# First query product between the key products, a third PSUM bank for gated products, and the low-rank down product on four column groups

## The chip, the cores and the metric

One core of a Trainium2 chip runs the whole program in one launch. The metric is the device time of that launch in microseconds, lower is better; each time given is the median of several runs. The engines are PE (TensorE, matrix products; its weight loads are shown apart as PEld), DVE (VectorE), ACT (ScalarE), POOL (GpSimd) and SP (SyncE, which mostly issues DMAs).

## What is computed

A block of a perceiver for 64 tokens of width 512 with a context of 6272 rows. In short:

```python
# 1. cross attention: 32 query heads in 8 groups of 4, head width 128, softmax over 6272 keys
q = layernorm(x) @ Wq + bq;  k, v = split(ctx @ Wkv + bkv)
x = x + softmax(q k^T / sqrt(128)) v @ Wo + bo
# 2. a block of 4-bit coded weights (table of 16 values, one scale for 64 inputs) with rank-16 parts
z = layernorm(x)
lin(z, W, A, B) = z @ W^T + (z @ A^T) @ B^T
a = (lin_q(z) + lin_k(z) + lin_v(z)) / 3;   y = z + lin_o(a)
h = silu(lin_g(y)) * lin_u(y)               # width 1792
x = x + y + lin_d(h)                        # lin_d: 1792 -> 512, A_down [16,1792], B_down [512,16]
# 3. base product plus decoded experts through a real Fourier matrix
x = x + z @ W_base^T + b_base + 0.5 * fourier(sum of masked low-rank products)
```

## The kernel before

**Attention (nearly all of the span).** The context is cut into seven chunks of 896 rows, kept transposed as four slabs of 128 features (`KT` = 4). For each chunk and each of 8 key heads PE runs `block_work`: scores of the head, the output product of the head before (`prev_values`), for each even head the values of two heads (`values`), the keys of the next head (`project_keys`), and the transposes of the probabilities (`turn_probs`). Most products are three matmuls on a high and a low part of each factor (`split_matmuls`, L73 to L75); ACT writes the high part and DVE the low one. Beside this POOL, ACT and DVE expand the coded weights, one tile of 128x512 for each of the 56 blocks, and SP writes each to `expanded_weights` in device memory; two more (`EXTRA`) are expanded after the attention into `extra_tiles`.

**Start.** SP and ACT issue the first loads: `x` and the identity matrix `ident` (both on the semaphore `x_in`), the four slabs of the first chunk (`ctx_raw`), the first pieces of `Wkv` and `Wq`. DVE waits for `x_in` at 32, which takes both loads (L1465), makes the layer norm; PE turns `xhat` (L875), DVE copies it to `xt`. ACT rounds `wkv` piece 0 and the four slabs, DVE subtracts for the low parts (`split_first`, L1393). PE then runs the keys of the first head (L879 to L882: for each slab k, halves c = 0 and 1, three matmuls each), then `query_product(0)` (L677, 16 matmul records) and `query_turn(0)` (L687). Between the two ACT copies the product out (`query_out(0)`, L1112). DVE adds the bias and splits the query (`finish_query(0)`, L1381 to L1389), and the first scores wait for that (`q_split`). ACT's order there is: table load for Exp, wait for the bias vectors, the two halves of the keys, `query_out(0)`, `round_wkv(1)`, then four `lines` of the first coded tile. DVE's order: two halves of the keys, `finish_query(0)`, `split_wkv(1)`. Later queries (1 to 7) are made during the first two blocks. SP issues `load_wq(h)` for h of 2 and more only when product h - 2 is done (`q_psum`).

**End.** After attention come the output projection, the coded block and the base product. Weights of this part go through a ring of 22 slots, two tiles (2 x 256 KB) each, loaded by SP in the order of use (`load_slot`). After slot 34 SP issues `scales_of(NB + 1)`, which waits until POOL has finished expanding the first extra tile (`scaled`, L548), and only then slots 35 to 45. The gated part has three pairs and a shorter last step (`GU_PAIRS` = 3, `GU_STEPS` = 4). A pair takes four slots (slots 26 to 29, 30 to 33, 34 to 37), the last step slots 38 and 39, the down product slots 40 to 45. A pair is 16 matmul records of 512 columns and 8 for the low rank, into one PSUM bank of `GU_BANKS` = (5, 6) in turn (p_t and p_o in the trace). ACT takes exp of the gate, DVE does 1 + e, the reciprocal, and two products (L1558 to L1568, the last sets `h_ready`); PE transposes the result (`turn_gated`, L958) and DVE copies it to `ht` (`gated_t`, `h_t`). The order on PE is pair 0, pair 1, turn 0, pair 2, turn 1, last step, turn 2, down slots 40 to 42, turn 3, slots 43 to 45. Pair 2 uses the bank of pair 0. Then `low_down` (L1002): 14 products of 64 columns, 28 matmul records, all into PSUM rows 0 to 15; the two extra tiles (L1023); DVE copies the 16 rows to `e_small`, and `add_low_rank` multiplies by `lb_d` (L801, p_ot). Then the layer norm of the sum (`sum_rows`, L1340), the products with `z2t` and the store.

```python
for c in range(GU_PAIRS):
    gated_pair(c)                 # c >= 2: waits for h_ready of pair c - 2
    if c >= 1:
        turn_gated(c - 1)
gated_last()
turn_gated(GU_PAIRS - 1)
```

Of the kernel before, what the change touches and what calls it, by code (L numbers as in the profile page):

```python
# [18 lines left out]
HID = 512  # L19
KT = HID // P  # L20
# [108 lines left out]
def whole(nc, ctx_t, x, wq, bq, wkv, bk, bv, codes, scales, weights, wo, bo, lora_a, lora_a_down, lora_b, lora_b_down,  # L129
# [4 lines left out]
    with ExitStack() as st:  # L134
# [104 lines left out]
        def place_in_turn(place, tensors):  # L239
# [20 lines left out]
        bb_sb, lb_d, w_four, z2t = place_in_turn("probs", (  # L260
            ("bb_sb", row), ("lb_d", [RANK, HID]), ("w_four", row), ("z2t", turned_rows)))
# [7 lines left out]
        GU_BANKS = (5, 6)  # L269
# [4 lines left out]
        x_in, vecs_in, coef_in = sem("x_in"), sem("vecs_in"), sem("coef_in")  # L274
# [21 lines left out]
        late = [(lb_d[:], lora_b_down)]  # L296
# [57 lines left out]
        def _(sp):  # L354
# [58 lines left out]
            sp.dma_start(ident[:], ident_in).then_inc(x_in, 16)  # L413
# [76 lines left out]
            for slot in range(WB + 6, SLOTS):  # L490
                load_slot(slot)
                if slot == WB + 12:
                    scales_of(NB + 1)
            for dst, src in late:
                sp.dma_start(dst, src).then_inc(late_in, 16)
# [8 lines left out]
        def _(pool):  # L504
# [121 lines left out]
            chunk(NCH - 1, 0, True)  # L626
            last_line(NB)
# [7 lines left out]
        def _(pe):  # L635
# [236 lines left out]

            pe.wait_ge(xhat_ready, 1)
# [5 lines left out]
            for k in range(KT):  # L879
                pe.wait_ge(first_split, k + 1)  # L880
                for c in range(2):
                    project_keys(k_bank(NKV - 1, c), 0, 0, c, k)  # L882
            query_product(0)
            query_turn(0)
# [77 lines left out]
            def gated_pair(c):  # L962

                bank = pb[GU_BANKS[c % 2]]
                if c == 0:
                    pe.wait_ge(gated_in, 16 * len(gateds))
                if c >= 2:
                    pe.wait_ge(step("h_ready"), c - 1)
# [10 lines left out]
            def gated_last():  # L979

                bank = pb[GU_BANKS[GU_PAIRS % 2]]
                pe.wait_ge(step("h_ready"), GU_PAIRS - 1)
# [16 lines left out]
            def low_down(first, last):  # L999

                for t in range(first, last):
                    m = nc.tensor.matmul(pb[RANK_BANK][0:RANK, 0:TOK], lad[:, t], ht[:, t], start=(t == 0),  # L1002
                                         stop=(t == FT - 1))
                return m

            for c in range(GU_PAIRS):
                gated_pair(c)
                if c >= 1:
                    turn_gated(c - 1)
            gated_last()  # L1010
            turn_gated(GU_PAIRS - 1)
            for n in range((FT - EXTRA) // 2):
                pe.wait_ge(step("h_t"), n // 2 + 1)
                stream(down_psum, [ht[:, 2 * n + j] for j in range(2)], n == 0)
                if n == 2:
                    turn_gated(GU_PAIRS)
# [10 lines left out]
            add_low_rank(down_psum, e_small[:, 3], lb_d[:]).then_inc(step("d_psum"), 1)  # L1027
# [21 lines left out]
        def _(act):  # L1049
# [136 lines left out]
            nc.scalar.activation(alpha[:, 3, 0:1], ident[:, 0:1], ACT.Exp)  # L1186
# [3 lines left out]
            query_out(0)  # L1190
            round_wkv(1)
            act.wait_ge(offsets_ready, 1)
# [18 lines left out]
            nc.scalar.activation(w_four[:], pb[DOWN_BANK][:, 0:TW // 2], ACT.Copy, scale=0.5).then_inc(step("folded_out"), 1)  # L1211
            lines(NB + 1)
            load_table(ACT.Exp, 1)
            for c in range(GU_STEPS):
# [4 lines left out]
                nc.scalar.activation(gate[:, c % 2, 0, 0:w], pb[GU_BANKS[c % 2]][:, 0:w], ACT.Exp,  # L1219
# [7 lines left out]
        def _(dve):  # L1227
# [237 lines left out]
            dve.wait_ge(x_in, 32)  # L1465
# [13 lines left out]
            for k in range(KT):  # L1479
                split_first(k)  # L1480
            dve.wait_ge(vecs_in, 48)
            for c in range(2):
                split_keys(c, k_bank(NKV - 1, c), 0, c)
            finish_query(0)
            split_wkv(1)
# [67 lines left out]
            for c in range(GU_STEPS):  # L1553

                bank = pb[GU_BANKS[c % 2]]
# [21 lines left out]
            nc.vector.tensor_copy(e_small[:, 3], pb[RANK_BANK][0:RANK, 0:TOK]).then_inc(step("e_d"), 1)  # L1577
# [99 lines left out]
```

## Time and profile before

| what | us |
|---|---|
| median of 3 runs | 1048.53 (1047.41, 1048.53, 1054.11) |
| the profiled execution | 1053.61 |
| its span, first to last instruction | 1051.7 |
| PE busy | 1017.2 (97% of the span) |
| DVE busy | 756.2 |
| ACT busy | 589.9 |
| POOL busy | 474.4 |
| data moved | 98.80 MB, mean 94 GB/s |
| mean granted PE clock | 0.997 |

The span is that of one execution under the profiler. A row of a timeline gives start, duration, engine, line, operation, output<-input, count, and in brackets how long the engine was idle before and what ended the idle time. One matrix product of full-precision numbers shows as two or more matmul records.

### The profile page before, as it was taken

What the parts mean: (1) busy time and instruction counts of PE and PEld (TensorE: products, weight loads), DVE (VectorE), ACT (ScalarE), POOL (GpSimd) and SP (SyncE); (2) the same over time, 40 slices, a digit from 0 to 9 for tenths busy, and PEclk for the clock granted to TensorE, in tenths of its full rate; (3) what the DMA queues carried; (4) which work ended last, traced back from release to release, by engine and by line L of the source; (5) the groups of instructions that cost most, each with busy time, mean ns of one, the idle gap of its engine ahead of it and who ended that gap; (6) DMA issues with size and microseconds to landing.
All of it is one profiled execution on the core that took longest, in us unless ns stands there. A gap on an engine that the chain in (4) does not pass through costs nothing.

```text
span 1051.7 us, 19647 instructions
## 1 busy us (share of the span) xinstructions
PE 1017.2 (97%) x7067; PEld 934.9 (89%) x7067; DVE 756.2 (72%) x1676; ACT 589.9 (56%) x1249; POOL 474.4 (45%) x636
## 2 busy tenths in 40 slices
PE   5989999999999999999999999999999999999988
PEld 4879889989999999999999999999999999999644
DVE  4566777768777787668777687777876778766664
ACT  4355565546655666556755566555665556655420
POOL 2334544454535554444544545445544445444330
PEclk9999999999999999999999999999999999999999
DMA  7851121222212122122211222211212215344966
GB/s 255 259 161 45 59 64 41 69 71 67 64 46 64 62 75 61 44 73 59 68 59 56 70 63 64 63 55 57 74 59 66 60 41 175 109 151 121 299 216 196
DMA packets 73440, 98.80 MB, mean 94 GB/s; under 512 B 8640, under 2 KB 42448, under 8 KB 73344
## 3 DMA queue, kind: packets, MB, share of 16 engines
q1 hardware_dynamic: 72352, 96.02, 29.6%
q10 hardware_dynamic: 896, 1.51, 0.4%
q8 instruction: 56, 0.92, 0.3%
q14 instruction: 40, 0.33, 0.1%
q0 software_dynamic: 96, 0.02, 0.0%
HBM read 82.71 MB, written 14.81 MB: 93 GB/s over the span
## 4 chain that ended last, share of the span: by engine, by line
PE 85%; DVE 5%; DMA 4%; POOL 2%; ACT 2%; issue 1%; POOLq 0%; SPq 0%; DVEq 0%
PE p_kv L73 18%; PE p_kv L74 18%; PE p_kv L75 18%; PE p_t L667 7%; PE p_o L73 4%; PE p_o L74 4%; PE p_o L75 4%; PE p_s L73 2%; PE p_s L74 2%; PE p_s L75 2%; PE p_s L750 2%; DMA expanded_weights<-slots 1%; DMA ctx_st<-in_ctx_t 1%; DVE slots L1279 1%; PE p_o L677 1%; PE p_ot L655 1%
## 5 line engine op out<-in xcount | busy, mean ns | idle before, releaser
L522 POOL TENSOR_SCALAR slots<-code 128x512 f32<-128x512 bf16 x232 | 154.6, 666 | 229.1 <-DVE slots L1283 158.3
L1279 DVE TENSOR_TENSOR slots<-slots 128x512 f32<-128x512 f32 x232 | 175.9, 758 | 3.0 <-POOL slots L522 1.2
L542 POOL TENSOR_TENSOR slots<-slots 128x512 f32<-128x512 f32 x58 | 75.8, 1306 | 205.7 <-DVE slots L1279 205.7
L1088 ACT ACTIVATE slots<-code,drop_and_offsets 128x512 f32<-128x512 bf16 x232 | 148.4, 714 | 30.7 <-POOL slots L542 30.7
L1232 DVE TENSOR_TENSOR v_lo<-p_kv,v_hi 128x256 fp32r<-128x256 f32 x196 | 83.2, 424 | 109.4 <-ACT v_hi L1053 108.5
L1234 DVE SCALAR_TENSOR_TENSOR k_lo<-p_kv,bk_sb,k_hi 128x448 fp32r<-128x448 f32 x112 | 76.3, 682 | 106.1 <-ACT k_hi L1053 105.2
L1244 DVE TENSOR_TENSOR pt_lo<-p_t,pt_hi 128x512 fp32r<-128x512 f32 x224 | 133.3, 617 | 25.6 <-ACT pt_hi L1064 25.6
L1053 ACT ACTIVATE v_hi<-p_kv 128x256 fp32r<-128x256 f32 x196 | 75.0, 384 | 136.5 <-PE p_kv L75 135.7
L1053 ACT ACTIVATE k_hi<-p_kv,bk_sb 128x448 fp32r<-128x448 f32 x112 | 70.9, 634 | 134.6 <-PE p_kv L75 133.9
L1064 ACT ACTIVATE pt_hi<-p_t 128x512 fp32r<-128x512 f32 x224 | 115.0, 542 | 41.7 <-PE p_t L667 41.7
L73 PE MATMUL p_kv<-wkv_hi,ctx_even_hi 128*128 128x256 f32 x448 | 126.4, 282 | 1.9 <-DVE v_lo L1232 1.9
L75 PE MATMUL p_kv<-wkv_hi,ctx_even_lo 128*128 128x256 f32 x448 | 125.9, 281 | 0.0
L74 PE MATMUL p_kv<-wkv_lo,ctx_even_hi 128*128 128x256 f32 x448 | 125.8, 281 | 0.0
L667 PE MATMUL p_t<-ident,probs 128*128 128x128 f32 x784 | 113.9, 273 | 4.0 <-DVE pt_lo L1244 3.1
L1131 ACT ACTIVATE probs<-probs,mins 128x896 f32<-128x896 f32 x112 | 115.5, 1032 | 0.0
L667 PEld LDWEIGHTS p_t<-ident,probs 128*128 128x128 f32 x784 | 95.0, 140 | 20.7 <-DVE pt_lo L1244 5.2
L73 PE MATMUL p_o<-pt_hi,v_hi 128*128 128x256 f32 x392 | 111.0, 283 | 0.0
L74 PE MATMUL p_o<-pt_lo,v_hi 128*128 128x256 f32 x392 | 110.9, 283 | 0.0
L75 PE MATMUL p_o<-pt_hi,v_lo 128*128 128x256 f32 x392 | 110.8, 283 | 0.0
L73 PE MATMUL p_kv<-ctx_even_hi,wkv_hi 128*128 128x448 f32 x256 | 100.2, 391 | 3.2 <-DVE ctx_even_lo L1393 2.7
L73 PE MATMUL p_kv<-wkv_hi,ctx_odd_hi 128*128 128x256 f32 x336 | 94.3, 281 | 1.5 <-DVE v_lo L1232 1.5
L74 PE MATMUL p_kv<-wkv_lo,ctx_odd_hi 128*128 128x256 f32 x336 | 95.1, 283 | 0.0
(224 smaller groups left out, 2692.5 us busy)
## 6 DMA issues: line engine op xcount, KB each, us to landing
code<-in_codes SPq DMA_DIRECT2D x58, 256.0 KB, 2.7
scale<-in_scales SPq DMA_DIRECT2D x116, 128.0 KB, 3.1
expanded_weights<-slots SPq DMA_DIRECT2D x56, 256.0 KB, 2.1
ctx_st<-in_ctx_t SPq DMA_DIRECT2D x96, 112.0 KB, 2.0
ring_hi<-expanded_weights SPq DMA_DIRECT2D x22, 256.0 KB, 5.4
ring_lo<-expanded_weights SPq DMA_DIRECT2D x22, 256.0 KB, 5.4
wq_hi<-in_wq SPq DMA_DIRECT2D x4, 1024.0 KB, 6.8
wq_lo<-in_wq SPq DMA_DIRECT2D x4, 1024.0 KB, 8.4
```

Of the source, the lines that this page charges most:

```text
L73: nc.tensor.matmul(out, hi, rhi, start=start, stop=False)
L74: nc.tensor.matmul(out, hi, rlo, start=False, stop=False)
L75: return nc.tensor.matmul(out, lo, rhi, start=False, stop=stop)
L522: nc.gpsimd.tensor_scalar(slots[:, slot, :], code16[:], LINES[j][0], LINES[j][1], ALU.mult, ALU.add).then_inc(pool_lines, 1)
L667: m = nc.tensor.transpose(p_t[:, c % 2, col:col + P], probs[:, r, t * P:(t + 1) * P], ident[:])
L1053: nc.scalar.activation(dst, src, ACT.Identity, bias=0.0 if bias is None else bias).then_inc(kv_rounded, 1)
L1064: nc.scalar.activation(pt_hi[:, 2 * c:2 * c + n, :].rearrange("p t q -> p (t q)"), p_t[:, c % 2, 0:n * ROWS], ACT.Copy).then_inc(pt_rounde ...
L1088: nc.scalar.activation(slots[:, slot, :], code16[:], ACT.Identity, bias=offsets[:, k:k + 1], scale=LINES[j][0]).then_inc(act_lines, 1)
L1131: nc.scalar.activation(probs[:, r, :], probs[:, r, :], ACT.Exp, bias=mins[:, h, r, now:now + 1], scale=-1.0, accum_out=rowsum[:, par, r:r ...
L1232: nc.vector.tensor_tensor(dst, src, hi.bitcast(F32), ALU.subtract).then_inc(kv_split, 1)
L1244: nc.vector.tensor_tensor(pt_lo[:, 2 * c:2 * c + n, :].rearrange("p t q -> p (t q)"), p_t[:, c % 2, 0:n * ROWS], pt_hi[:, 2 * c:2 * c + n, ...
L1279: nc.vector.tensor_tensor(slots[:, slot, :], slots[:, slot, :], slots[:, other, :], ALU.max).then_inc(merged, 1)
```

## The change

It has five edits.

1. **Start.** `ident` gets a semaphore of its own, so DVE waits for `x` alone and PE for `ident` as well. On PE `query_product(0)` stands after slab 1 of the first keys and `query_turn(0)` between slabs 2 and 3. On ACT the Exp table load reads `offsets` instead of `ident`, then come `round_wkv(1)`, `query_out(0)` and the keys. On DVE `split_wkv(1)` and `finish_query(0)` stand ahead of the keys.
2. **Gated products.** Three PSUM banks (5, 6 and 2) instead of two. The three pairs run one after the other on PE without a wait for a bank; turn 0 comes after them, then the last step (which waits for `h_ready` of pair 0), turn 1, down slots 40 and 41, turn 2, slots 42 and 43, turn 3, slots 44 and 45.
3. **Low-rank down product.** Product t goes to PSUM rows 32 (t mod 4) and the 15 that follow, so four partial sums stand in four column groups of PE. DVE copies 112 rows to `e_d`, and `lb_d` holds the matrix four times at the same rows with zeros between, so that `add_low_rank` adds the four parts.
4. **Its loads.** POOL clears `lb_d` when the last transposes of the probabilities are done, SP waits for that and issues four loads of `lb_d` instead of one.
5. **ACT's second Exp table load** stands ahead of `lines(NB + 1)` instead of behind it.

```diff
-        bb_sb, lb_d, w_four, z2t = place_in_turn("probs", (
-            ("bb_sb", row), ("lb_d", [RANK, HID]), ("w_four", row), ("z2t", turned_rows)))
+        bb_sb, lb_d, e_d, w_four, z2t = place_in_turn("probs", (
+            ("bb_sb", row), ("lb_d", [3 * 32 + RANK, HID]), ("e_d", [3 * 32 + RANK, TOK]), ("w_four", row), ("z2t", turned_rows)))
...
-        GU_BANKS = (5, 6)
+        GU_BANKS = (5, 6, 2)
...
-        late = [(lb_d[:], lora_b_down)]
+        late = [(lb_d[32 * i:32 * i + RANK, :], lora_b_down) for i in range(4)]
...
-            sp.dma_start(ident[:], ident_in).then_inc(x_in, 16)
+            sp.dma_start(ident[:], ident_in).then_inc(ident_in_sb, 16)
...
+            sp.wait_ge(step("lb_d_cleared"), 1)
             for dst, src in late:
...
             chunk(NCH - 1, 0, True)
+            wait_apart(pool, pt_psum, 4 * NB, pool_passed)
+            nc.gpsimd.memset(lb_d[:], 0.0).then_inc(step("lb_d_cleared"), 1)
             last_line(NB)
...
+            pe.wait_ge(ident_in_sb, 16)
             pe.wait_ge(xhat_ready, 1)
...
             for k in range(KT):
+                if k == KT - 1:
+                    query_turn(0)
                 pe.wait_ge(first_split, k + 1)
                 for c in range(2):
                     project_keys(k_bank(NKV - 1, c), 0, 0, c, k)
-            query_product(0)
-            query_turn(0)
+                if k == 1:
+                    query_product(0)
...
-                bank = pb[GU_BANKS[c % 2]]
+                bank = pb[GU_BANKS[c % 3]]
...
-                if c >= 2:
-                    pe.wait_ge(step("h_ready"), c - 1)
...
-                pe.wait_ge(step("h_ready"), GU_PAIRS - 1)
+                pe.wait_ge(step("h_ready"), GU_PAIRS - 2)
...
-                    m = nc.tensor.matmul(pb[RANK_BANK][0:RANK, 0:TOK], lad[:, t], ht[:, t], start=(t == 0),
-                                         stop=(t == FT - 1))
+                    group = t % 4 * 32
+                    m = nc.tensor.matmul(pb[RANK_BANK][group:group + RANK, 0:TOK], lad[:, t], ht[:, t], start=(t < 4),
+                                         stop=(t >= FT - 4))
...
             for c in range(GU_PAIRS):
                 gated_pair(c)
-                if c >= 1:
-                    turn_gated(c - 1)
+            turn_gated(0)
             gated_last()
-            turn_gated(GU_PAIRS - 1)
+            turn_gated(1)
             for n in range((FT - EXTRA) // 2):
                 pe.wait_ge(step("h_t"), n // 2 + 1)
                 stream(down_psum, [ht[:, 2 * n + j] for j in range(2)], n == 0)
-                if n == 2:
+                if n == 1:
+                    turn_gated(2)
+                if n == 3:
                     turn_gated(GU_PAIRS)
...
-            add_low_rank(down_psum, e_small[:, 3], lb_d[:]).then_inc(step("d_psum"), 1)
+            add_low_rank(down_psum, e_d[:], lb_d[:]).then_inc(step("d_psum"), 1)
...
-            nc.scalar.activation(alpha[:, 3, 0:1], ident[:, 0:1], ACT.Exp)
+            act.wait_ge(offsets_ready, 1)
+            nc.scalar.activation(alpha[:, 3, 0:1], offsets[:, 0:1], ACT.Exp)
+            round_wkv(1)
+            query_out(0)
             act.wait_ge(vecs_in, 48)
             for c in range(2):
                 round_keys(c, k_bank(NKV - 1, c), 0, c)
-            query_out(0)
-            round_wkv(1)
-            act.wait_ge(offsets_ready, 1)
             lines(0, True)
...
+            load_table(ACT.Exp, 1)
             lines(NB + 1)
-            load_table(ACT.Exp, 1)
...
-            dve.wait_ge(x_in, 32)
+            dve.wait_ge(x_in, 16)
...
+            split_wkv(1)
             dve.wait_ge(vecs_in, 48)
+            finish_query(0)
             for c in range(2):
                 split_keys(c, k_bank(NKV - 1, c), 0, c)
-            finish_query(0)
-            split_wkv(1)
...
-            nc.vector.tensor_copy(e_small[:, 3], pb[RANK_BANK][0:RANK, 0:TOK]).then_inc(step("e_d"), 1)
+            nc.vector.tensor_copy(e_d[:], pb[RANK_BANK][0:3 * 32 + RANK, 0:TOK]).then_inc(step("e_d"), 1)
```

## Rows read from the trace of the kernel before

**Rows 1.** The page, busy time of each engine.
```profile
PE 1017.2 (97%) x7067; PEld 934.9 (89%) x7067; DVE 756.2 (72%) x1676; ACT 589.9 (56%) x1249; POOL 474.4 (45%) x636
```

**Rows 2.** Timeline of PE at the start: start, duration, work, idle before.
```profile
11.87 0.71 PE L73 MATMUL p_kv<-ctx_even_hi,wkv_hi 128*128 128x448 f32 x1 [2.74 <-DVE ctx_even_lo L1393]
...
17.23 0.39 PE L75 MATMUL p_kv<-ctx_even_hi,wkv_lo 128*128 128x448 f32 x1
...
19.39 1.95 PE L677 MATMUL p_o<-wq_hi,xt 128*64 128x256 f32 x16
...
23.63 0.47 PE L73 MATMUL p_s<-k_hi,q_hi 128*128 128x448 f32 x1 [1.37 <-DVE q_lo L1389]
...
29.70 0.38 PE L73 MATMUL p_kv<-wkv_hi,ctx_even_hi 128*128 128x256 f32 x1
```

**Rows 3.** Timeline of DVE at the start.
```profile
6.32 0.69 DVE L1466 BATCH_NORM_STATS2 stats<-x_in_sb 64x6 f32<-64x512 f32 x1 [6.32 <-DMA ident<-in_ident]
...
10.64 4.09 DVE L1393 TENSOR_TENSOR ctx_even_lo<-ctx_raw,ctx_even_hi 128x896 fp32r<-128x896 f32 x4
19.70 1.28 DVE L1234 SCALAR_TENSOR_TENSOR k_lo<-p_kv,bk_sb,k_hi 128x448 fp32r<-128x448 f32 x2 [4.97 <-ACT k_hi L1053]
```

**Rows 4.** Timeline of SP at the start, the issues of loads.
```profile
0.75 0.59 SPq L412 DMA_DIRECT2D x_in_sb<-in_x  x1
...
2.94 0.74 SPq L406 DMA_DIRECT2D wq_hi<-in_wq  x1
3.73 0.86 SPq L410 DMA_DIRECT2D wkv_raw<-in_wkv  x1
```

**Rows 5.** Timeline of ACT at the start, the issue of slabs 0 and 2.
```profile
1.46 1.29 ACTq L1180 DMA_DIRECT2D ctx_raw<-in_ctx_t  x2
```

**Rows 6.** DMA view, windows 1:2 and 3.5:4.5: size, us from issue to landing.
```profile
ctx_raw<-in_ctx_t ACTq DMA_DIRECT2D x1, 448.0 KB, 6.6
...
x_in_sb<-in_x SPq DMA_DIRECT2D x1, 128.0 KB, 3.5
...
wq_hi<-in_wq SPq DMA_DIRECT2D x1, 1024.0 KB, 10.5
wkv_raw<-in_wkv SPq DMA_DIRECT2D x1, 512.0 KB, 11.2
```

**Rows 7.** Stretches: PE, PEld, DVE, ACT, POOL busy, granted clock, DMA share, GB/s.
```profile
24.00:26.00 2.00, 2.00 (x7) 1.78 (x6) 1.44 (x4) 1.16 (x2) 0.00 (x0) 0.52 1.00 331
...
992.00:994.00 2.00, 1.42 (x14) 0.90 (x15) 1.50 (x2) 0.38 (x1) 1.80 (x2) 1.00 1.06 409
...
1024.00:1026.00 2.00, 2.00 (x8) 0.60 (x9) 1.93 (x4) 0.00 (x0) 0.72 (x1) 0.55 1.00 331
```

**Rows 8.** The chain that ended last, 44 to 110 us: start, duration, what.
```profile
64.85 7.82 DMA wq_lo<-in_wq
```

**Rows 9.** Timeline of PE at the end.
```profile
1023.82 0.44 PE L958 MATMUL p_kv<-ident,gate 128*128 128x128 f32 x2 [1.88 <-DVE gate L1568]
...
1029.45 1.08 PE L975 MATMUL p_t<-lb_gu,e_small 16*64 16x256 f32 x8
...
1034.04 0.44 PE L958 MATMUL p_kv<-ident,gate 128*128 128x128 f32 x2 [0.69 <-DVE gate L1568]
...
1040.15 1.74 PE L1002 MATMUL p_t<-ht,lad 128*16 128x64 f32 x28
...
1045.33 0.65 PE L1033 MATMUL p_t<-z2t,en 128*40 128x64 f32 x16 [0.59 <-DVE z2t L1352]
```

**Rows 10.** Timeline of SP at the end, the issues of slots 44 and 45.
```profile
1029.16 1.97 SPq L385 DMA_DIRECT2D ring_odd<-expanded_weights  x4
```

**Rows 11.** DMA view of 1031:1032, the last tile of slot 45.
```profile
ring_odd<-expanded_weights SPq DMA_DIRECT2D x1, 256.0 KB, 7.1
```

**Rows 12.** Timeline of DVE at the end, the sum that starts the last layer norm.
```profile
1043.60 0.42 DVE L1340 SCALAR_TENSOR_TENSOR xb<-p_ot,y_xa 128x256 f32<-128x256 f32 x1 [1.46 <-PE p_ot L801]
```

**Rows 13.** Timeline of POOL at the start, its largest clearing of memory.
```profile
1.00 0.95 POOL L576 MEMSET acc<- 128x1024 f32 x1
```

More of the change, by code:

```diff
@@ L273, in whole @@
         rows_in, gated_in = sem("rows_in"), sem("gated_in")
-        x_in, vecs_in, coef_in = sem("x_in"), sem("vecs_in"), sem("coef_in")
+        x_in, ident_in_sb, vecs_in, coef_in = sem("x_in"), sem("ident_in_sb"), sem("vecs_in"), sem("coef_in")
         ln_step, var_ready, std_ready, xhat_ready = sem("ln_step0"), sem("var_ready0"), sem("std_ready0"), sem("xhat_ready0")
@@ L979, in gated_last @@
             def gated_last():
-                bank = pb[GU_BANKS[GU_PAIRS % 2]]
-                pe.wait_ge(step("h_ready"), GU_PAIRS - 1)
+                bank = pb[GU_BANKS[GU_PAIRS % 3]]
+                pe.wait_ge(step("h_ready"), GU_PAIRS - 2)
                 for k in range(KT):
@@ L1218, in _ @@
                     act.wait_ge(step("one_plus"), c - 1)
-                nc.scalar.activation(gate[:, c % 2, 0, 0:w], pb[GU_BANKS[c % 2]][:, 0:w], ACT.Exp,
+                nc.scalar.activation(gate[:, c % 2, 0, 0:w], pb[GU_BANKS[c % 3]][:, 0:w], ACT.Exp,
                                      scale=-1.0).then_inc(step("exp_gate"), 1)
@@ L1553, in _ @@
             for c in range(GU_STEPS):
-                bank = pb[GU_BANKS[c % 2]]
+                bank = pb[GU_BANKS[c % 3]]
                 w = 2 * P if c < GU_PAIRS else P
```

## Prediction

> **What bounds the kernel now.** I read the page first. PE is busy for 97% of the span [rows 1], so the long middle is bound by PE, and no edit touches it. What can move is the start, before PE is fed, and the end, a chain of short steps. So I next read the timelines of all engines over the first 42 us and the last 67 us, then where the DMAs land, then the stretches with their granted clock, and last the chain that ended last from 44 to 110 us, to see whether an early gain lives on.
>
> At the start the reader is to see three losses. First, PE begins its keys at 11.87, released by the low part of slab 0 [rows 2], and the DVE row that opens that chain waits until 6.32 for the identity matrix, not for `x` [rows 3]. Second, from the end of the keys (19.39, where the query product starts) to the first scores at 23.63, PE goes through the query: product, copy, turn, bias and split, the last wait 1.37 us long [rows 2]. Third, right behind that thin stretch the granted clock is 0.52 (the lower level, 1.2 GHz) between 24 and 26 us, with PE busy throughout [rows 7]. At the end PE waits 1.88 us for the gate of pair 0, then runs pair 2 at a clock of 0.55, then waits 0.69 us for pair 2's gate [rows 7, 9].
>
> **Edit 1, waiting for `x` alone.** `x` lands at 0.75 + 3.5 = 4.25 [rows 4, 6]; the norm starts there instead of at 6.32, 2.1 us sooner [rows 3]. Not all of it counts. ACT has to round slab 0, which lands at 1.46 + 6.6 = 8.06 [rows 5, 6]. Rounding takes a little under 1.0 us (a quarter of DVE's 4.09 for four slabs is 1.02, an upper bound from the nearest row [rows 3]), so DVE can begin the low part at about 9.1 instead of 10.64. Gain 1.55 us; PE starts keys at 10.3. The bounds are 0 (another load late) and 2.1.
>
> **Edit 1, the query among the keys.** Today 4.24 us lie between the end of the keys and the first scores (23.63 - 19.39) [rows 2]. Afterwards the product and the turn stand earlier in PE's line: 1.95 us [rows 2] and about 0.37 us (the two transposes of a later turn, 1023.82 up to where pair 2 follows [rows 9]), together 2.3 us of PE, a little less overlapped. Behind the keys only their own rounding is left: DVE's row for both halves starts at 19.70, so half 0 is done 0.64 later at 20.34, 0.95 us after 19.39 [rows 2, 3]. So 4.24 becomes 2.3 + 0.95 = 3.25, and with an extra 0.1 either way the gain is 1.0. Needed for that: the query weights by the end of slab 1 (10.3 + 4.6 = 14.9, as twelve matmuls at the cold pace of (17.23 - 11.87)/14 = 0.38 us [rows 2]) and they land at 2.94 + 10.5 = 13.44; and piece 1 of `wkv`, which ACT now rounds ahead of the query copy, lands at 3.73 + 11.2 = 14.93 [rows 4, 6]. ACT needs about one microsecond more (1024 columns, against DVE's 4.09 for 3584 [rows 3]), so it is free at 16.0, while the product ends at about 17.1. Both covers hold, with 1.4 and 1.1 us to spare. If they go, PE stands in `query_turn(0)` with slab 3 and all scores behind it. DVE's bias and split of the query, the 1.37 us of PE's wait [rows 2], lie beside slab 3. SP's `load_wq(2)` waits for the first product and so moves from 21.3 (19.39 + 1.95 [rows 2]) to about 17; behind it in SP's line are two pieces of `wkv` and a tile of codes, and they move with it.
>
> **The clock after it.** Twelve score matmuls and the second query product fill 23.63 to 29.70, 6.07 us. At the warm pace (ten matmuls of the same width in 17.23 to 19.39, 0.216 each) they take 12 x 0.216 + 1.95 = 4.54 [rows 2]. The reduced clock costs 1.5 us. With PE's two idle stretches gone and one of 0.9 us left, I expect no fall and take the 1.5; bounds 0 and 1.5. The row at 992 shows a stretch with PE busy 1.42 of 2 us and the clock whole [rows 7], which is why 0.9 us of idle time should not bring it down. Start in all: 1.55 + 1.0 + 1.5 = 4.05, say 4.1; values of the first block begin at 25.6 instead of 29.70.
>
> **Does it live on?** The chain passes a load of query weights of 7.82 us at 64.85 [rows 8], and PE waits for it. But its issue waits for an earlier query product, so it comes sooner by the same amount; so do the context pieces, each issued when POOL has emptied the staging tile. I count all 4.1.
>
> **Edit 2, three banks.** The waits of 1.88 and 0.69 us go, since by the new order pair 2, the last step and two down slots stand ahead of turns that wait. The clock of 0.55 over two microseconds costs at least 0.9 [rows 7]. So PE alone would be at `low_down` by 1040.15 - 1.88 - 0.9 - 0.69 = 1036.7 or sooner [rows 9]. What is late next is the DMA queue: the last tile of slot 45 is the fourth of the issues from 1029.16 to 1031.13, so it starts near 1030.6 and lands 7.1 us on, at 1037.7 [rows 10, 11]. Those loads are chained to POOL's first extra tile, which nothing here speeds up. A down slot takes PE (1040.15 - 1034.04 - 0.37 - 0.3)/6 = 0.91 us [rows 9]. So the down stream ends at 1037.7 + 0.9 = 1038.6 instead of 1040.15: gain 1.5. Bounds: 0 (clock falls in the gaps between slots), 1.5 unless the loads themselves come sooner. DVE is not the bound: pair 2 comes at least 2.8 us sooner, and from its end (1029.45 + 1.08) to its turn at 1034.04 is 3.5 us [rows 9], so turn 3 stands well ahead of slot 45.
>
> **Edit 3, four column groups.** 28 matmul records now take 1.74 - 0.07 = 1.67 us, 60 ns each, in one group. The 16 records of L1033 have the same 64 columns and alternate between two groups: 0.65 us less the last one's tail of 0.2 leaves 0.45, 28 ns each [rows 9]. Four groups are not in the trace: between 60 ns (no overlap beyond one) and 15 ns (four at once). I take 28 ns, the nearest row: 0.8 us, a gain of 0.85; bounds 0 and 1.25. The Trainium skill (TensorEngine Tiling (Array Packing), Theoretical Speedup) gives up to four times for a width of 32 or less; by it the 28 would take 0.42 us and the gain would be 1.25. The same page (Instruction Overhead) says each matmul costs about 60 cycles however few its columns, 25 ns at 2.4 GHz: an estimate by it is 0.7 us, and the two-group row of 28 ns sides with this one. The copy of 112 rows instead of 16 has the same 64 columns and lies beside the extra tiles; `add_low_rank` has the same columns.
>
> **Edits 4 and 5.** POOL's clearing is 512 columns, about half of the 0.95 us for 1024 [rows 13]; it lies in POOL's idle time ahead of the merge of the first extra tile, and would cost 0.5 us if it did not. SP's wait for it is long past when `late` is issued. Three more issues (about 0.5 us each, from four in 1.97 [rows 10]) stand ahead of the base weights, 1.5 us; the queue there is 7.1 us behind its issues [rows 11], so they only add 96 KB. Needed are `lb_d` at about 1040.5 and the base weights at about 1043.5. The table load moves off ACT's line ahead of the first gate, but DVE's merges, not ACT, hold that gate: 0.
>
> **Sum.** 4.1 + 1.5 + 0.85 = 6.45 us. The profiled execution would go from 1053.6 to 1047.1. It is 5.1 above the median, which lies among two runs at 1047.4 and 1048.5 and one at 1054.1; the steps removed are the same in each, so the median goes from 1048.5 to 1042.0, 0.6% less.
>
> **Rivals.**
> - *The clock did not fall in the timed runs of before.* Both stretches at half clock come from one execution. Then the start gives 2.6, and the end loses its 0.9 or more of margin at pair 2, which brings the old end to about 1039.2: the stream gains 0.6 and the groups 0.85. In all 4.05, so 1044.5. Against it: both falls stand behind PE's thinnest stretches. The Trainium skill (TensorE: Matmul & The Clock Gate, Part 1) says that the gate runs freely and does not restart with a kernel, so that its steps fall differently from run to run; by that rule this rival is real, and the trace, one execution, can't refute it. Chance 17%.
> - *The ramp swallows the start.* Up to 75 us the transfers, not PE, set the pace, so query weights and context pieces land when they do today. The 7.82 us load speaks for it [rows 8]. Only the end's 2.35 is left: 1046.2. Chance 15%.
> - *Slower: the query copy behind piece 1 of `wkv`.* ACT can't copy the query before that piece has landed and PE can't pass `query_turn(0)`. In the profile it lands 1.1 us before it would hurt; each microsecond more costs one. From 14.93 + 1.1 + 6.45 = 22.5 on, the whole change is a loss; landing at 33 gives 1059. Nothing like it is in the rows: chance 3%.
> - *More than summed.* PE's clock rises sooner after an earlier start, and the queue at the end drains faster: up to 2 us for the first (half of the 5.4 us cold stretch is 2.7 [rows 2]); with drift between the measured runs, 1038 or less. Chance 6%.
>
> **How the numbers follow.** Forecast 59%, its own range 1040 to 1044; rivals 17, 15, 3 and 6%. A measurement of this kernel can tell about 1% from no change, 10.5 us. Leaving 2 in 10 out and taking the unknown bounds in: 1038.5 to 1047.5. Faster by over 1% (below 1038) 6%, within 1% 91%, slower 3%.
>
> **What would show it.** DVE's first row at 4.3; PE's first key matmul at 10.3; first scores near 20.9 with less than 1 us of idle ahead; granted clock 1.00 from there on; the second block's work 4 us sooner, the wait for query weights as long as before. At the end, no PE wait for L1568; small waits for slots 36 to 45 instead; `low_down` 1.5 us sooner from the end of POOL's first extra tile, 28 records in 0.8 us; DVE's L1340 2.3 us sooner than 1043.60 [rows 12] by that measure. Wrong would be: idle time of PE at `query_turn(0)`, a clock of 0.5 in the down stream, 28 records in 1.7 us, or a longer wait between 30 and 75 us.

## The result and the profile after

| | before | after |
|---|---|---|
| median of 13 runs each, us | 1049.10 (1047.41 to 1054.11) | 1045.81 (1043.25 to 1046.88) |
| the profiled execution / its span | 1053.61 / 1051.7 | 1045.97 / 1044.1 |
| PE busy | 1017.2 | 1013.6 |

The ratio of after to before, taken from all runs, is 0.9958 [0.9945, 0.9971]: 0.42% less, 4.4 us (3.0 to 5.8). The medians alone lie 3.3 us apart. The forecast was 6.45 us less, 1042.0, range 1038.5 to 1047.5. The two profiled executions lie 7.6 us apart, far more than the runs do. So this document is about two questions: does each step stand in the trace, and what do two single executions say.

Timeline of PE at the start, after (columns as in [rows 2]):

```profile
10.96 0.71 PE L73 MATMUL p_kv<-ctx_even_hi,wkv_hi 128*128 128x448 f32 x1 [4.06 <-DVE ctx_even_lo L1399]
...
14.40 0.36 PE L73 MATMUL p_kv<-ctx_even_hi,wkv_hi 128*128 128x448 f32 x1
...
15.10 1.95 PE L680 MATMUL p_o<-wq_hi,xt 128*64 128x256 f32 x16
...
18.30 0.38 PE L690 MATMUL p_ot<-ident,q_part 128*128 128x128 f32 x2
...
21.11 0.44 PE L73 MATMUL p_s<-k_hi,q_hi 128*128 128x448 f32 x1 [1.19 <-DVE k_lo L1240]
...
25.55 0.39 PE L73 MATMUL p_kv<-wkv_hi,ctx_even_hi 128*128 128x256 f32 x1
```

DVE and ACT at the start, after (against [rows 3]):

```profile
3.57 0.69 DVE L1472 BATCH_NORM_STATS2 stats<-x_in_sb 64x6 f32<-64x512 f32 x1 [3.57 <-DMA x_in_sb<-in_x]
...
9.71 2.09 DVE L1399 TENSOR_TENSOR ctx_even_lo<-ctx_raw,ctx_even_hi 128x896 fp32r<-128x896 f32 x2 [1.22 <-ACT ctx_even_hi L1122]
```
```profile
8.73 1.79 ACT L1122 ACTIVATE ctx_even_hi<-ctx_raw 128x896 fp32r<-128x896 f32 x2 [1.65 <-DMA ctx_raw<-in_ctx_t]
...
17.09 0.39 ACT L1118 ACTIVATE q_part<-p_o 128x256 f32<-128x256 f32 x1 [0.57 <-PE p_o L680]
```

The norm starts 2.75 us sooner, but the keys only 0.91: ACT now waits 1.65 us for slab 0, which lands at 8.73 and not at 8.06. The query copy is released by its product, so `wkv` piece 1 holds nothing up. The first scores wait for the keys' low part, no longer for the query. Values begin at 25.55, 4.15 us sooner than 29.70 [rows 2]. The load of query weights that PE waits for ends at 67.64, 5.0 us sooner than in [rows 8], and PE's wait for it is 1.8 us instead of 2.3:

```profile
60.36 7.28 DMA wq_lo<-in_wq
```

PE and DVE at the end, after (against [rows 9, 12]):

```profile
1018.13 1.08 PE L761 MATMUL p_s<-ring_hi,yt 128*64 128x512 f32 x4
...
1029.46 1.08 PE L753 MATMUL p_ot<-ring_lo,ht 128*64 128x256 f32 x8 [0.21 <-DMA ring_lo<-expanded_weights]
...
1032.79 1.08 PE L753 MATMUL p_ot<-ring_odd,ht 128*64 128x256 f32 x8 [0.90 <-DMA ring_odd<-expanded_weights]
1033.81 0.63 PE L1007 MATMUL p_t<-ht,lad 128*16 128x64 f32 x28
1034.37 1.08 PE L1029 MATMUL p_ot<-extra_tiles,ht 128*64 128x256 f32 x8
```
```profile
1036.00 0.42 DVE L1346 SCALAR_TENSOR_TENSOR xb<-p_ot,y_xa 128x256 f32<-128x256 f32 x1 [1.29 <-PE p_ot L804]
```

Both waits for the gate are gone and waits for down slots stand in their place, the longest for slot 45, 0.90 us. The 28 records of the low-rank product take 0.56 us up to the next product, 20 ns each.

One row of the stretches, after (columns as in [rows 7]), shows what two profiles can't settle: here the granted clock fell in pair 0, to 0.50 and so to the lower of its two levels (1.2 GHz), a place that it left alone before.

```profile
1008.00:1010.00 2.00, 2.00 (x7) 0.79 (x5) 1.10 (x1) 1.09 (x2) 1.44 (x2) 0.50 0.02 4
```

### The profile page after: what moved, and what is told of

It is laid out like the page before. It is cut to its first block, busy times and chain, and to the rows that moved or that the text cites. A ratio compares the mean times of both kernels' runs of the same rounds, so it can differ in the third digit from the quotient of the medians.

```text
span 1044.1 us, 19651 instructions
## 1 busy us (share of the span) xinstructions
PE 1013.6 (97%) x7067; PEld 932.1 (89%) x7067; DVE 758.2 (73%) x1676; ACT 590.5 (57%) x1249; POOL 473.0 (45%) x637
## 4 chain that ended last, share of the span: by engine, by line
PE 87%; DMA 4%; DVE 4%; ACT 2%; POOL 2%; issue 1%; SPq 0%; ACTq 0%; POOLq 0%; DVEq 0%
PE p_kv L73 18%; PE p_kv L74 18%; PE p_kv L75 18%; PE p_t L670 7%; PE p_o L73 4%; PE p_o L74 4%; PE p_o L75 4%; PE p_s L73 2%; PE p_s L74 2%; PE p_s L75 2%; PE p_s L753 2%; PE p_o L680 1%; DMA expanded_weights<-slots 1%; DMA ctx_st<-in_ctx_t 1%; PE p_ot L658 1%; DVE slots L1285 1%
## 5 line engine op out<-in xcount | busy, mean ns | idle before, releaser
L1070 ACT ACTIVATE pt_hi<-p_t 128x512 fp32r<-128x512 f32 x224 | 115.0, 542 | 41.7 <-PE p_t L670 41.6
L1137 ACT ACTIVATE probs<-probs,mins 128x896 f32<-128x896 f32 x112 | 115.5, 1032 | 0.0
```

What stands on the lines that cost most here:

```text
L1070: nc.scalar.activation(pt_hi[:, 2 * c:2 * c + n, :].rearrange("p t q -> p (t q)"), p_t[:, c % 2, 0:n * ROWS], ACT.Copy).then_inc(pt_rounde ...
L1137: nc.scalar.activation(probs[:, r, :], probs[:, r, :], ACT.Exp, bias=mins[:, h, r, now:now + 1], scale=-1.0, accum_out=rowsum[:, par, r:r ...
```

## Experiments

The theories: the sum holds in each execution (theory 1), or some of its terms are events of the one profiled execution, above all the falls of the clock (theory 2). All kernels were timed beside the kernel before, in four groups.

**The kernel before once more.** No edit.

> The kernel before, unchanged, to see other executions of it. Theory 1 (the sum as forecast holds in each execution, the profiled one is typical): every trace shows the clock near half in the first scores (24 to 28 us) and in gated pair 2, span near 1052. Theory 2 (the clock fell in the profiled execution and not in most timed ones): the executions differ by 1.5 us or multiples of it, and a trace of a faster one shows a granted clock of 1.00 in one or both places; median 1048.5 to 1049.5.

Median 1049.07, ratio 0.9997 [0.9982, 1.0012]. Its profiled execution took 1047.57, span 1045.7, six less than the first one's. PE at the start, then the only stretches below 0.97, and the waits of PE between 40 and 980 us (us in total, times, longest):

```profile
10.88 0.71 PE L73 MATMUL p_kv<-ctx_even_hi,wkv_hi 128*128 128x448 f32 x1 [2.74 <-DVE ctx_even_lo L1393]
...
22.59 0.47 PE L73 MATMUL p_s<-k_hi,q_hi 128*128 128x448 f32 x1 [1.84 <-DVE q_lo L1389]
```
```profile
1018.00:1020.00 2.00, 2.00 (x8) 0.68 (x8) 1.93 (x4) 0.00 (x0) 0.75 (x1) 0.66 1.02 318
1020.00:1022.00 2.00, 2.00 (x6) 0.49 (x4) 1.93 (x4) 0.00 (x0) 1.79 (x2) 0.50 1.05 357
```
```profile
PE p_kv L73 <- DVE v_lo L1232: 0.8, 1, 0.8
```

The clock stayed whole in the first scores, though PE had waited even longer ahead of them (1.84 us), and values began at 27.07. Keys began 1.0 us sooner for no edit, because the identity matrix landed 1.0 us sooner: DVE's first row stands at 5.33 instead of 6.32. In the middle PE waited 0.8 us for `v_lo`, in the first profile 3.4. These three (1.0, 1.6 and 2.6 us) make 5.2 of the 6 us between two executions of one kernel. The clock fell in pair 2 in both. So theory 2 holds for the start, and theory 1 still stands for pair 2.

**Start alone, end alone.**

The first is the kernel before with edit 1, the second the changed kernel with edit 1 taken back. A cut of the second one's difference to the changed kernel:

```diff
-                if k == 1:
-                    query_product(0)
+            query_product(0)
+            query_turn(0)
...
-            dve.wait_ge(x_in, 16)
+            dve.wait_ge(x_in, 32)
```

> Edit 1 alone (own semaphore for ident, query product among the keys, new orders on ACT and DVE); the end is that of before. Theory 1: 4.1 us under before, 1045.0, first values at 25.6 instead of 29.70. Theory 2 (clock falls not in every execution): 2.6 under, 1046.5, though the trace has the values 4 us sooner than the profiled before. Theory 3 (the ramp's loads swallow it): within 0.5 of before, the wait for query weights near 65 us longer by what was gained.

> Edits 2 to 5 alone (three banks, four column groups, loads, table); the start is that of before. Theory 1: 2.35 us under before, 1046.8. Theory 2: 1.45 under, 1047.7. From the end of POOL's first extra tile to DVE's L1340 row it takes 2.2 us less than before in the trace by both. Start and end alone add up to the whole change in both.

Start: median 1046.43, ratio 0.9965 [0.9950, 0.9979], 3.7 us less. End: 1047.64, ratio 0.9975 [0.9958, 0.9992], 2.6 less. That the transfers swallow the start's gain (theory 3, the rival of the swallowed ramp) falls: it is in the time. Between theory 1 (4.1 and 2.35) and theory 2 (2.6 and 1.45) the times can't choose: both lie inside the intervals (2.2 to 5.2 for the start, 0.8 to 4.4 for the end). The start-only trace has the old end without a fall in pair 2; the clock fell in pair 0 instead, and PE then waited 0.18 us for the gate, not 1.88. Turn 0 began 12.52 us after `y` all the same, so a fall at that place costs the old end nothing.

**The change again, beside two halves of edit 1.**

```diff
 # e5_x_only
-            sp.dma_start(ident[:], ident_in).then_inc(x_in, 16)
+            sp.dma_start(ident[:], ident_in).then_inc(ident_in_sb, 16)
-            dve.wait_ge(x_in, 32)
+            dve.wait_ge(x_in, 16)
 # e6_query_only: the new orders on PE, ACT and DVE, with dve.wait_ge(x_in, 32)
```

> The changed kernel, unchanged, beside its parts on one chip. If the parts add up: the sum of what start alone and end alone gave (3.65 and 2.6 us by the ratios 0.9965 and 0.9975), 6.3 under before. If start and end cover one another or the parts were measured too high: 3.3 to 4.4 under, as at first. In the trace: first scores near 21.0, values near 25.5, clock whole in both.

> Of edit 1 only the semaphore of its own for ident (and the table load that reads offsets). Forecast term 1.55; by the traces so far (keys begin at 11.87, 10.88, 11.56 with the old wait and at 10.96, 9.98, 10.63 with the new one) 0.9. Rival: 0, if the slabs' landing alone sets the start of the keys.

> Of edit 1 only the query product among the keys with the new orders on ACT and DVE; DVE waits for x and ident as before. From first key matmul to first scores: 10.1 us against 11.7 before, of which 1.0 is the forecast term and the rest where the clock rises. No fall of the clock in the first scores in the trace; the rival that such a fall was one execution's says that it makes no difference to the median, 1.0 to 1.6 under before, against 2.5 by the forecast's sum of its two terms.

The change: 1044.78, ratio 0.9950 [0.9931, 0.9969], 5.0 us by the medians, in line with the first measurement. `x` alone: 1050.42, 1.0003 [0.9987, 1.0020], nothing that can be told. Query alone: 1048.14, 0.9980 [0.9962, 0.9999], 1.7 us by the medians, 2.1 by the ratio; its interval reaches from 0.1 to 4 us. Its trace had no fall up to the last product; a start and an old end of such an execution:

```profile
10.91 0.71 PE L73 MATMUL p_kv<-ctx_even_hi,wkv_hi 128*128 128x448 f32 x1 [2.74 <-DVE ctx_even_lo L1395]
...
20.87 0.44 PE L73 MATMUL p_s<-k_hi,q_hi 128*128 128x448 f32 x1 [1.12 <-DVE k_lo L1236]
```
```profile
1015.81 0.44 PE L960 MATMUL p_kv<-ident,gate 128*128 128x128 f32 x2 [1.88 <-DVE gate L1570]
1016.18 1.08 PE L758 MATMUL p_t<-ring_hi,yt 128*64 128x512 f32 x4
...
1030.77 1.74 PE L1004 MATMUL p_t<-ht,lad 128*16 128x64 f32 x28
```

The same wait of 1.88 us that stood ahead of a fall three times (before, before again, `x` alone) brought none here.

**Banks alone, groups alone.**

```diff
 # e8_banks_only: edits 2 and 5 on the kernel before, a cut:
-        GU_BANKS = (5, 6)
+        GU_BANKS = (5, 6, 2)
 # e9_groups_only: edits 3 and 4 on the kernel before, a cut:
+                    group = t % 4 * 32
```

> Edits 2 and 5 alone: three banks with the new order of turns; the low-rank product stays in one group, the start is old. Forecast term 1.5. By the traces the stage from the turn of y to DVE's L1340 row took 32.3 us twice before, each with a clock fall in pair 2, and 30.6 in the kernel with the old end but without a fall there; so 1.0 with a fall in before and less than 0.5 without: 0.5 to 1.0 under before in the median. Waits for slots stand in the trace.

> Edits 3 and 4 alone: four column groups for the low-rank product, its clearing and loads; all else old. Forecast 0.85. By the traces 28 records take 0.56 us instead of 1.67, so 1.1 under before. Rival: the copy of the low-rank sums now ends behind the extra tiles, and part of it comes back.

Banks: 1049.18, 0.9994 [0.9979, 1.0010]. Groups: 1049.03, 0.9996 [0.9981, 1.0011]. Neither can be told from nothing by the time, so only the traces size them (table below). The groups' own stage is plain there: from the first low-rank record to DVE's sum it takes 2.20 us against 3.45, and the copy to `e_d` holds nothing up. The rival falls.

The times of the parts don't add up to those of the whole. Start and end alone make 3.7 + 2.6 = 6.3 us, the whole 4.4 and 5.0; `x` alone and query alone make 1.8 of the start's 3.7, banks and groups 1.0 of the end's 2.6. Each of these has an interval of 1.4 to 2 us to either side, so none is a contradiction, and below the two halves the times can't say what a part is worth.

**Slots ahead of the scale.**

```diff
 # e3_slots_first, on the changed kernel; e10_before_slots_first: the same on the kernel before
                 load_slot(slot)
-                if slot == WB + 12:
-                    scales_of(NB + 1)
+            scales_of(NB + 1)
 # e7_slots_turn, on the changed kernel
-                if slot == WB + 12:
+                if slot == WB + 20:
                     scales_of(NB + 1)
-                if n == 1:
+                if n == 2:
                     turn_gated(2)
```

> The changed kernel with SP's scale load for the last extra tile (which waits for POOL) moved behind slots 35 to 45, so that these load from about 998 us on. Theory 1 (the end of the changed kernel is bound by the landing of slot 45): PE's waits for slots (0.2 and 0.9 us) go, 1.1 us under the changed kernel, about 1044.7. Rival (DVE's gates bind right behind it): the waits turn into waits for the gate or for h_t, 0.3 us or less gained.

> The kernel before with the scale load for the last extra tile behind slots 35 to 45. If the landing of slots binds only once the gated pairs have three banks, nothing is gained: within 0.3 of before. Rival (the slots bind already): 1.5 to 2.5 under, as in the changed kernel (3.8 by the medians).

> The changed kernel with the scale load for the last tile behind slot 42 instead of slot 34, and turn 2 behind the third down slot instead of the second. In the trace of slots 35 to 45 first, PE still waited 1.03 us at turn 2 for the gate, and POOL 1.64 us for the late scale. Theory: DVE's gates bind there, and 0.9 us more is gained, 1041.1. Rival: the wait moves to turn 3 or to h_t of slot 44, nothing gained, 1042.

On the changed kernel: 1042.01, ratio 0.9922 [0.9903, 0.9940] to before; 3.8 us under the change's first measurement by the medians and by the ratios, 2.9 under its second by the ratios (0.9950 - 0.9922), more than the 1.1 expected. On the kernel before: 1050.03, 1.0006 [0.9990, 1.0021], nothing. So the landing of the slots did bind in the changed kernel, and removing it pays there and not in the kernel before. In the first one's trace SP issues the last slots 6.5 us after the turn of `y` (1011.10 - 1004.62), against 18.1 in the change (1023.98 - 1005.87); PE waits for the gate instead, 1.03 us. SP's queue in the change, then SP's and PE's in slots first:

```profile
1023.98 1.97 SPq L385 DMA_DIRECT2D ring_odd<-expanded_weights  x4
```

```profile
1011.10 2.20 SPq L385 DMA_DIRECT2D ring_odd<-expanded_weights  x4
```
```profile
1025.96 0.44 PE L963 MATMUL p_kv<-ident,gate 128*128 128x128 f32 x2 [1.03 <-DVE gate L1573]
```

With the turn moved too (1042.80, 0.9931 [0.9909, 0.9953]) the wait is 0.43 us, for `h_t`, and the stage is 0.5 us shorter in the trace, not the 0.9 expected. The runs can't tell the two apart:

```profile
1026.22 1.08 PE L753 MATMUL p_ot<-ring_hi,ht 128*64 128x256 f32 x8 [0.43 <-DVE ht L1551]
```

Both beat the kernel before. Slots first lies under the change's first measurement with no overlap of the intervals, and touches that of its second; slots and turn, measured beside the change, is 2.0 us under it by the medians, with intervals that overlap. So these two are the best versions here, and slots first is some 3 us under the change.

**Spare products where PE waits.** This was to isolate the clock. Results of the spare products are unused.

```diff
             query_product(0)
+            keep_busy(2)
             query_turn(0)
+            keep_busy(6)
...
                 gated_pair(c)
+                if c == 1:
+                    for j in range(7):
+                        nc.tensor.matmul(wo_psum[HALVES[j % 2], 0:TW // 2], zts[0], qkv_sum[:, 0, HALF_COLS[j % 2]],
+                                         start=True, stop=True)
```

> The kernel before, with spare products on PE where it only waits (results unused, outputs the same): 2 and 6 products of 448 columns around the first query's turn (waits of 0.48 and 1.37 us), 7 of 256 columns ahead of turn 0 of the gated products (1.88 us). It tells what the falls of the clock cost by themselves. Falls in the first scores stood in 3 of 7 traces with the old order there, 1.6 us each; with the old end 5 of 6 traces lost 1.6 us to one fall, in three of them in pair 2. Theory: no fall at either place, scores to values 4.5 us, pair 2 at full clock, so 0.7 + 0.8 = 1.5 us under before in the median. Rival: a fall comes wherever PE is thin next, or products that start late push the chain; within 0.5 of before.

1049.42, 1.0007 [0.9994, 1.0021]: nothing was gained, and the expected 1.5 us lie outside the interval. The clock was 1.00 in every stretch of the start and, up to the last product, of the end. But it fell at another place, right behind a wait for query weights, where two of the other kernels also show a fall. The product there takes 3.31 us instead of 1.95, and the wait ahead of it is the longest of all traces:

```profile
70.32 3.31 PE L677 MATMUL p_o<-wq_lo,xt 128*64 128x256 f32 x16 [3.09 <-DMA wq_lo<-in_wq]
```
```profile
72.00:74.00 2.00, 2.00 (x10) 0.93 (x7) 0.00 (x0) 0.33 (x1) 0.90 (x2) 0.50 0.61 185
```

So both halves of the rival stand in this trace: a fall where PE is thin next, and a chain pushed late. PE at the end:

```profile
1034.26 1.08 PE L750 MATMUL p_ot<-ring_lo,ht 128*64 128x256 f32 x8 [0.19 <-DMA ring_lo<-expanded_weights]
...
1036.02 1.08 PE L750 MATMUL p_ot<-ring_odd,ht 128*64 128x256 f32 x8 [0.68 <-DMA ring_odd<-expanded_weights]
1037.55 1.08 PE L750 MATMUL p_ot<-ring_odd,ht 128*64 128x256 f32 x8 [0.45 <-DMA ring_odd<-expanded_weights]
1038.56 1.74 PE L1008 MATMUL p_t<-ht,lad 128*16 128x64 f32 x28
```

Pair 2 at full clock, and PE waits 1.3 us for slots instead: the product starts 28.98 us after the turn of `y`, as in the profiles with a fall (28.85). So in this execution the slots stood close behind the clock even in the old end. It is one execution: in the two other traces with the old place of the slots and no fall in pair 2 (query only, start only) PE waited for no slot.

**All traces beside one another**, from the PE and DVE timelines (us). Keys begin with the first key matmul. Slow keys are those of its 24 key matmuls whose record takes over 0.5 us; the clock rises behind the last of them. Scores and values stand for their first matmul, y for the start of the two transposes of `y` (1011.30 before). DVE's sum starts the last layer norm, and DVE's last row is the one ahead of the store. The last column names where the clock fell while PE had work; "weights" is the stretch near 70 us behind the wait for query weights.

| trace | keys begin | slow keys | keys to scores | scores to values | y to low-rank product | y to DVE's sum | y to DVE's last row | clock fell in |
|---|---|---|---|---|---|---|---|---|
| before | 11.87 | 14 | 11.76 | 6.07 | 28.85 | 32.30 | 37.26 | first scores, pair 2 |
| before again | 10.88 | 11 | 11.71 | 4.48 | 28.88 | 32.32 | 37.29 | pair 2 |
| x only | 11.02 | 8 | 11.52 | 4.48 | 28.78 | 32.22 | 37.18 | pair 2 |
| query only | 10.91 | 8 | 9.96 | 4.45 | 27.48 | 30.93 | 35.89 | nowhere |
| start only | 9.98 | 8 | 9.90 | 4.51 | 27.17 | 30.62 | 37.24 | pair 0, last products |
| groups only | 11.47 | 8 | 11.14 | 4.50 | 29.15 | 31.35 | 36.31 | pair 2 |
| banks only | 11.26 | 15 | 11.99 | 6.07 | 27.94 | 31.39 | 36.35 | first scores, weights, pair 0 |
| end only | 11.56 | 8 | 11.05 | 4.47 | 28.12 | 30.31 | 35.27 | weights |
| after | 10.96 | 8 | 10.15 | 4.44 | 27.94 | 30.13 | 35.10 | pair 0 |
| after again | 10.58 | 10 | 10.48 | 4.45 | 28.49 | 30.68 | 35.64 | nowhere |
| slots first | 10.63 | 10 | 10.21 | 4.46 | 25.78 | 27.97 | 32.94 | nowhere |
| slots and turn | 10.99 | 9 | 10.28 | 4.45 | 25.27 | 27.46 | 32.43 | nowhere |
| before, slots first | 11.43 | 13 | 11.66 | 6.07 | 27.17 | 30.61 | 37.23 | first scores, pair 0, last products |
| spare products | 11.43 | 12 | 11.66 | 4.53 | 28.98 | 32.43 | 37.39 | weights |

**The granted clock of the timed runs.** A profile shows where the clock fell in one execution; the mean granted clock of a timed run shows how much it fell in that run. In the profiles three falls made it 0.995, two 0.996 or 0.997, one 0.998 and none 1.000. Of the 108 runs of the kernel before that were timed in the experiments only four had 1.000, and the mean is 0.9967. That is 3.5 us of clock time (0.0033 x 1050), about two falls of 1.6 us. Their times go with it:

| mean granted clock, kernel before | runs | mean time, us |
|---|---|---|
| 1.000 | 4 | 1046.5 |
| 0.998 | 31 | 1048.6 |
| 0.996 or 0.997 | 47 | 1049.7 |
| 0.995 and less | 26 | 1051.9 |

The changed kernel had 0.9991 (13 runs, 7 of them at 1.000) and 0.9997 (7 runs, 5 of them). Start alone had 0.9970, end alone 0.9978, query alone 0.9982, `x` alone 0.9960, banks 0.9971, groups 0.9970. The spare products had 0.9979 against 0.9971 for the kernel before beside them, so they took away a quarter of the lost clock time and not all of it.

## Why the prediction came out as it did

The range held the time and the direction was right; the size was 1.5 times the measured one (6.45 against 4.4). Term by term, with means over the table:

- **Waiting for `x` alone, forecast 1.55: 0.65.** Keys begin at 11.35 on the mean of eight old starts and at 10.69 on the mean of six new ones. The mechanism was right, and the binding load was named, slab 0. Both ends of the difference were taken from one execution. The identity matrix landed at 6.32 in it and at 5.33 to 5.87 in the seven other old starts; slab 0 was taken to land at 8.06, and ACT could begin on it only at 8.73 in the changed kernel's profile. Beside that, keys move by up to 1 us between executions of one kernel.
- **The query among the keys, forecast 1.0: 1.0, and 0.4 that isn't its own.** Keys to scores take 11.55 on the mean of seven old orders and 10.16 on that of six new ones, 1.4 less. The old orders have 11.0 slow key matmuls on the mean, the new ones 8.8. A slow one costs 0.16 us more (0.38 against 0.22, [rows 2]), so 0.4 of the 1.4 is the sooner rise of the clock. The new order did not bring that rise: in all six it came by the tenth key matmul, and the query product stands behind the twelfth. Both covers held in the trace, piece 1 of `wkv` with less to spare than forecast (ACT was free 0.57 us ahead of the query copy, not 1.1).
- **The clock after it, forecast 1.5: 0.7.** This step failed. A fall cost 1.6 us, as worked out (6.07 against 4.48), but it stands in three of seven traces with the old order; in none of six with the new one. That the new order spares it is not shown either. The three falls are in the three old orders whose clock rose last (13 to 15 slow keys). The four others with 8 to 11 had none, and all six new ones had 8 to 10. Nor do the falls go with longer idle time ahead, as the prediction had it: PE waited 1.37 us ahead of the scores in the three with a fall, and 1.66 to 2.09 in the four without. What sets them off is open. The prediction took the event of one execution for a property of the kernel, although it had the rival for it. The Trainium skill (TensorE: Matmul & The Clock Gate, Part 1) says that the same kernel shows different counts of slow matmuls from run to run, and the traces agree: 14 and 11 slow keys in two executions of the kernel before.
- **It lives on: held.** From first values to the last query product it is 41.9 us on the mean of seven old orders and 41.6 on that of six new ones, and from there to `y` 937.7 and 937.8. The rival of the swallowed ramp falls.
- **Three banks, forecast 1.5: about 0.3 up to the low-rank product.** This was the largest miss. y to that product takes 28.39 on the mean of six old ends and 28.12 on that of four new ones. The queue was named as what is late next, and it is. But the old end had two floors one right behind the other, and the sum counted only one of the two stretches that the fall in pair 2 covers, 0.9 us ("at least"):

```profile
1026.00:1028.00 2.00, 2.00 (x8) 0.56 (x6) 1.93 (x4) 0.00 (x0) 1.82 (x2) 0.60 1.08 363
```

  With both it is 1.7 us (2 x 0.45 + 2 x 0.40), and the old end without the fall would be at `low_down` at 1038.45, 27.15 us after y: that is what start only shows (27.17; query only 27.48), and already sooner than the 1038.6 forecast for the new end. The second floor was taken from one execution too: slot 45 landed 26.4 us after y in the profile before, but PE reached it 26.9 to 28.0 us after y in the traces where it waits for it. So all of this term's gain hangs on the fall. With the falls that showed, y to DVE's last row is 37.2 to 37.3 in four of five untouched old ends and 35.1 to 35.6 in three new ones; the one old end without a fall has 35.89.
- **Four column groups, forecast 0.85: 1.25.** It took 20 ns a record, below the two-group row of 28. With the copy the stage went from 3.45 to 2.19. By the prediction's estimate from the Trainium skill (TensorEngine Tiling (Array Packing), Instruction Overhead), about 60 cycles for each matmul or 25 ns, it should not have gone below 25, and the measurement decides against that floor. The bound of up to four times on the same page (Theoretical Speedup), here 15 ns, wasn't reached either.
- **Edits 4 and 5, forecast nothing: nearly so.** POOL clears `lb_d` in 0.52 us while it would have been idle, `late` is issued without a wait. But in all six traces with the clearing POOL takes up the first extra tile's scale 0.3 us later after y, and in the four of them with the old place of the scale load that load follows 4.8 us after y and slot 45 18.1, against 4.5 and 17.8 in the six others with that place (the spare products aside, where a later stop in SP's queue makes 18.1 of it). As the queue binds, these 0.3 us are on the path. Why POOL is later the rows don't say. Before and after:

```profile
1014.53 1.28 POOL L548 TENSOR_TENSOR extra_tiles<-slots,scale 128x512 f32<-128x512 f32 x1 [0.27 <-POOL slots L542]
```
```profile
1009.38 1.27 POOL L549 TENSOR_TENSOR extra_tiles<-slots,scale 128x512 f32<-128x512 f32 x1 [0.56 <-PE p_t L761]
```

The sum of these, 0.65 + 1.4 + 0.7 + 0.3 + 1.25 = 4.3, meets the measured 4.4. It meets it more closely than means of four to eight executions deserve, and part of it is what the executions happened to bring (the 0.4 of the sooner rise). The rival "the clock did not fall in the timed runs" gave 4.05 and was nearest in the number, but that is luck: in 104 of 108 timed runs of the kernel before the clock fell, only not always where the first profile had it.

The timed runs say more of the clock than the table. In the runs of the kernel before, 0.001 of mean clock goes with 0.9 us (a straight line through the 108 runs). The change raised the mean clock by 0.0024 in the first measurement and 0.0030 in the second, so an estimate from these is that 2.1 to 2.7 of the 4.4 to 5.0 us go with the clock. The forecast counted 1.5 us for the fall at the start and 0.9 for that in pair 2: in sum about this size, but tied to two places, and the falls move. This is a relation and not a cause, as what makes PE wait lengthens a run and can also bring a fall. The one kernel meant to part the two, spare products, took away only a quarter of the lost clock time. Start alone gained 3.7 us at a mean clock of 0.9970, close to the 0.9967 of before, so its gain is hardly the clock's.

What stays open: what brings a fall at a place in one execution and not in the next; how much of the 4.4 us is the clock's own; and why slots first brought 2.9 to 3.8 us where its trace is 2.2 and 2.7 us shorter in the end than the two of the change (35.10 and 35.64 against 32.94); six runs are not sharp enough for the difference.

## What to carry to other kernels

A term that rests on a clock level or on one landing is one draw when it is read from one profiled execution: before it is added, read the same rows in a second execution of the unchanged kernel. The second one here had neither the late identity matrix nor the fall in the first scores. For the clock, count over the timed runs as well: their mean granted clock says how often it falls, the profile only where it fell once. Where two floors lie within a microsecond (a gate on DVE, a queue of weight slots), removing one gives the distance to the other, so look for the load that is chained to slow work by mere order in its queue: moving one scale load behind the last slots brought some 3 us on the changed kernel and nothing that can be told on the kernel before, as did the three banks alone.

## What the hardware showed that was not expected

- Four column groups ran 28 matmul records of 64 columns at 20 ns each, one group at 60 ns, two at 28.
- PE waits of 1.88 us at one place were followed by a fall of the granted clock to 0.5 in some executions and not in others (query only: none). At the start the longer waits (1.66 to 2.09 us, four traces) were followed by none and the shorter ones (1.37 us, three traces) by one each. Behind the wait for query weights near 70 us it fell after 2.27, 2.42 and 3.09 us, and did not after 2.2 and 2.35.
- A fall in pair 0 costs the old end nothing: turn 0 starts 12.5 us after y with it (start only) and without it (before), as the wait for the gate is shorter by as much.
- The middle, which no edit touches, took 936.2 to 938.9 us from the last query product to `y` in 14 traces; waits for `v_lo` near 226, 427 and 628 us, present or not, are most of it (3.4 us in one execution of before, 0.8 in the other).
